# Two layer-norm scalings move from VectorE to ScalarE in a two-layer graph network kernel

## The edit

The two VectorE functions `first_scaled` and `norm_end` are gone from VectorE and are made on ScalarE as `Identity(scale * v + bias)`, with `scale = rs` and `bias = -mean * rs` for each row. GpSimd makes the bias with two more small operations per norm: `nu = 0 - mean` and `nb = nu * rs`. On ScalarE `norm_end` stands between `leaky2` and `exp1(..., 0)`, and `first_scaled` between `exp2` and `pt_high(..., 0)`.

```diff
+            def first_scaled(p):                          # on ScalarE
+                if p.there():
+                    i = p.slot(2)
+                    after(act, S["nb0"], p)
+                    for b in range(2):
+                        nc.scalar.activation(x1[:, i, b], v0[:, b], ACT.Identity, bias=nb0[:, b:b + 1],
+                                             scale=rs0[:, b:b + 1]).then_inc(S["x1"], 1)
+
+            def norm_end(q):                              # on ScalarE
...
+                after(act, S["nb2"], q)
...
+                for b in range(2):
+                    nc.scalar.activation(out_sb[:, i, b], r_sb[:, b], ACT.Identity, bias=nb2[:, b:b + 1],
+                                         scale=rs2[:, b:b + 1]).then_inc(S["out"], 1)
...
                 leaky2(t.back(4))
+                norm_end(t.back(6))
                 exp1(t.back(2), 0)
                 elu_exp(t.back(3), 2)
                 exp1(t.back(2), 1)
                 elu_exp(t.back(3), 3)
                 exp2(t.back(4))
+                first_scaled(t.back(1))
                 pt_high(t.back(2), 0)
...
-            def first_scaled(p):                          # on VectorE
...
-                        nc.vector.tensor_scalar(x1[:, i, b], v0[:, b], mv0[:, b, 0:1], rs0[:, b:b + 1],
-                                                ALU.subtract, ALU.mult).then_inc(S["x1"], 1)
...
-            def norm_end(q):                              # on VectorE
...
-                    nc.vector.tensor_scalar(out_sb[:, i, b], r_sb[:, b], mv2[:, b, 0:1], rs2[:, b:b + 1],
-                                            ALU.subtract, ALU.mult).then_inc(S["out"], 1)
...
                 row_max1(t.back(2), 1)
-                norm_end(t.back(6))
                 max2(t.back(4))
...
                 reciprocal1(t.back(2), 1)
-                first_scaled(t.back(1))
 
                 after(dve, S["out"], t.back(6), 2)
...
+            def shift(t, mv, nu, mv_s, nu_s):             # on GpSimd
+
+                if t.there():
+                    after(pool, mv_s, t)
+                    nc.gpsimd.tensor_tensor(nu[:, :], zeros[:, :, 0, 0], mv[:, :, 0], ALU.subtract).then_inc(nu_s, 1)
...
+            def offset(t, nu, rs, nb, nu_s, rs_s, nb_s):  # on GpSimd
+
+                if t.there():
+                    after(pool, nu_s, t)
+                    after(pool, rs_s, t)
+                    nc.gpsimd.tensor_tensor(nb[:, :], nu[:, :], rs[:, :], ALU.mult).then_inc(nb_s, 1)
...
+                shift(t.back(6), mv2, nu2, S["mv2"], S["nu2"])
                 scales(t.back(6), mv2, ve2, rs2, S["mv2"], S["ve2"], S["rs2"])
+                offset(t.back(6), nu2, rs2, nb2, S["nu2"], S["rs2"], S["nb2"])
...
+                shift(t.back(1), mv0, nu0, S["mv0"], S["nu0"])
                 scales(t.back(1), mv0, ve0, rs0, S["mv0"], S["ve0"], S["rs0"])
+                offset(t.back(1), nu0, rs0, nb0, S["nu0"], S["rs0"], S["nb0"])
```

More of the change, by code:

```diff
@@ L194, in graph_layers @@
         rs0, rs1, rs2 = (sb(f"rs{i}", [P, 2]) for i in range(3))
+        nu0, nu2 = (sb(f"nu{i}", [P, 2]) for i in (0, 2))
+        nb0, nb2 = (sb(f"nb{i}", [P, 2]) for i in (0, 2))
         b0_all = out_sb[:, 0, 0, :]
@@ L232, in graph_layers @@
             mask_ones ident0 ident ad0 ad1 ad2 ad3 ad_done db
-            x_hi x_lo x_db ax ax_hi ax_lo b v0 bn0 mv0 ve0 rs0 x1 x1_hi x1_lo x1b c x1t f f_sb
+            x_hi x_lo x_db ax ax_hi ax_lo b v0 bn0 mv0 nu0 ve0 rs0 nb0 x1 x1_hi x1_lo x1b c x1t f f_sb
             s1a s1b s1c s1d s1 s1t t1 z l1 lm1 mk1 nm1 e1 rc1 pn pt pt_hi pt_lo
@@ L236, in graph_layers @@
             s2a s2b s2c s2d s2 s2t t2 z2 l2 lm2 mk2 nm2 e2 rc2 pt2 pt2_hi pt2_lo o ov oe ou o_sb vb
-            tr ot_hi ot_lo d1 relu d_hi d_lo d2 yv bn1 mv1 ve1 rs1 q r bn2 mv2 ve2 rs2 out
+            tr ot_hi ot_lo d1 relu d_hi d_lo d2 yv bn1 mv1 ve1 rs1 q r bn2 mv2 nu2 ve2 rs2 nb2 out
         """.split()
@@ L764, in d_high @@
                     nc.scalar.activation(d_hi[:, :, :], d_sb[:, :, :], ACT.Copy).then_inc(S["d_hi"], 1)
+            def first_scaled(p):
[6 more added lines that the diff above has]
+            def norm_end(q):
+                if not q.there():
+                    return
+                i = q.slot(2)
+                after(act, S["nb2"], q)
+                before = q.back(2)
+                if before.there():
+                    act.wait_ge(out_s[before.slot(4)], (before.turn + before.off // 4 + 1) * 16)
+                for b in range(2):
+                    nc.scalar.activation(out_sb[:, i, b], r_sb[:, b], ACT.Identity, bias=nb2[:, b:b + 1],
+                                         scale=rs2[:, b:b + 1]).then_inc(S["out"], 1)
             def step(t):
@@ L917, in first_norm @@
                     statistics(v0, bn0, S["bn0"])
-            def first_scaled(p):
[L920 to L923, removed]
-                        nc.vector.tensor_scalar(x1[:, i, b], v0[:, b], mv0[:, b, 0:1], rs0[:, b:b + 1],
-                                                ALU.subtract, ALU.mult).then_inc(S["x1"], 1)
             def max2(q):
@@ L1044, in last_statistics @@
                     statistics(r_sb, bn2, S["bn2"])
-            def norm_end(q):
[L1047 to L1055, removed]
-                    nc.vector.tensor_scalar(out_sb[:, i, b], r_sb[:, b], mv2[:, b, 0:1], rs2[:, b:b + 1],
-                                            ALU.subtract, ALU.mult).then_inc(S["out"], 1)
             def step(t):
```

## The program it belongs to

```python
def _layernorm(x, axis=-1, eps=1e-05):
    m = jnp.mean(x, axis=axis, keepdims=True)
    v = jnp.var(x, axis=axis, keepdims=True)
    return (x - m) / jnp.sqrt(v + eps)

x = _layernorm(x + _L0_gnn_ref(x, adj, W, b))      # first norm
x = _layernorm(x + _L1_gnn_ref(x, adj, ...))       # last norm; inside _L1 a third norm with gamma and beta
return x
```

## Where the time went without the edit

| quantity | value |
|---|---|
| time, median of 3 executions | 1910.32 us (1909.86 to 1912.96) |
| span of the profiled execution, first to last instruction | 1909.8 us |
| TensorE (PE) busy | 1736.3 us, 91% |
| VectorE (DVE) busy | 1758.1 us, 92% |
| ScalarE (ACT) busy | 1431.2 us, 75% |
| GpSimd (POOL) busy | 1524.3 us, 80% |
| chain of waits that ended last | DVE 59%, PE 22%, issue 14%, ACT 3%, POOL 1% |
| mean granted TensorE clock | 0.976 of full speed |

### Its profile

One profiled execution on the slowest core, in us unless ns is written; L12 is line 12 of the kernel. 1 busy time (PEld: TensorE's weight loads), 2 busy tenths in 40 slices (PEclk: granted clock), 3 DMA queues, 4 the chain that ended last, 5 costly groups with the idle time before them and its releaser, 6 DMA issues.

```text
span 1909.8 us, 41299 instructions
## 1 busy us (share of the span) xinstructions
PE 1736.3 (91%) x13376; PEld 1638.7 (86%) x13440; DVE 1758.1 (92%) x3602; ACT 1431.2 (75%) x3849; POOL 1524.3 (80%) x2005
## 2 busy tenths in 40 slices
PE   6899998999999998998999999999998989999994
PEld 6798898888888898898888888888888988988984
DVE  3789998989989999998999989899898999999995
ACT  3687777778778777777878778778777878878772
POOL 4688887878878788787888878788787888888873
PEclk7899999999999999999999999999999999999996
DMA  4000000000000000000000000000000000000000
GB/s 157 7 12 24 23 13 24 23 13 23 23 12 23 13 23 24 12 23 24 12 24 23 16 20 23 13 23 23 12 23 23 12 23 23 12 23 13 12 12 17
DMA packets 40800, 41.90 MB, mean 22 GB/s; under 512 B 2752, under 2 KB 40384, under 8 KB 40640
## 3 DMA queue, kind: packets, MB, share of 16 engines
q1 hardware_dynamic: 40640, 39.47, 6.8%
HBM read 22.69 MB, written 16.78 MB: 21 GB/s over the span
## 4 chain that ended last, share of the span: by engine, by line
DVE 59%; PE 22%; issue 14%; ACT 3%; POOL 1%; DVEq 0%; DMA 0%; SPq 0%; POOLq 0%; ACTq 0%; another core or an unknown queue 0%
PE bank L304 7%; DVE elu L864 7%; DVE out_sb L1056 6%; DVE x L924 6%; PE bank L306 6%; PE bank L305 6%; DVE y_lo L889 5%; DVE nm L1001 4%; DVE r_sb L1030 3%; DVE oe L987 3%; DVE pt_lo L852 3%; DVE bn L894 3%; DVE att L996 2%; DVE v L913 2%; DVE g_lo L942 2%
## 5 line engine op out<-in xcount | busy, mean ns | idle before, releaser
L1151 POOL TENSOR_TENSOR h_lo<-hv,h_hi 128x512 fp32r<-128x512 f32 x256 | 338.8, 1323 | 56.3 <-ACT h_hi L648 56.2
L304 PE MATMUL bank<-y_hi,w_hi 128*128 128x256 f32 x1024 | 303.8, 297 | 72.2 <-DVE v L913 72.2
L304 PE MATMUL bank<-wo_hi,h_hi 128*128 128x258 f32 x1024 | 300.4, 293 | 0.0
L306 PE MATMUL bank<-wo_hi,h_lo 128*128 128x258 f32 x1024 | 293.9, 287 | 0.0
L305 PE MATMUL bank<-wo_lo,h_hi 128*128 128x258 f32 x1024 | 292.1, 285 | 0.0
L305 PE MATMUL bank<-y_lo,w_hi 128*128 128x256 f32 x1024 | 288.7, 282 | 0.0
L306 PE MATMUL bank<-y_hi,w_lo 128*128 128x256 f32 x1024 | 288.6, 282 | 0.0
L304 PEld LDWEIGHTS bank<-y_hi,w_hi 128*128 128x128 f32 x1024 | 194.7, 190 | 89.3 <-DVE v L913 84.5
L663 ACT ACTIVATE y_hi<-bank 128x512 fp32r<-128x512 f32 x256 | 147.2, 600 | 88.6 <-PE bank L306 85.7
L642 ACT ACTIVATE elu<-bank 128x512 f32<-128x512 f32 x256 | 153.0, 598 | 79.7 <-PE bank L306 74.8
L305 PEld LDWEIGHTS bank<-wo_lo,h_hi 128*128 128x128 f32 x1024 | 199.8, 195 | 3.3
(11 more groups left out here) (163 smaller groups left out, 6412.9 us busy)
## 6 DMA issues: line engine op xcount, KB each, us to landing
x_in<-in_x SPq DMA_DIRECT2D x64, 256.0 KB, 2.8
out_x<-out_sb SPq DMA_DIRECT2D x64, 256.0 KB, 2.9
x1b<-in_w_heads_t SPq DMA_DIRECT2D x1, 1024.0 KB, 7.6
heads_in<-in_w_heads SPq DMA_DIRECT2D x1, 1024.0 KB, 9.5
hv<-in_w_t SPq DMA_DIRECT2D x1, 512.0 KB, 5.8
hv<-in_w_out_t SPq DMA_DIRECT2D x1, 512.0 KB, 5.5
out_sb<-in_w_out_t SPq DMA_DIRECT2D x1, 512.0 KB, 6.9
elu<-in_w SPq DMA_DIRECT2D x2, 256.0 KB, 8.1
```

The source lines that it names most:

```text
L304: nc.tensor.matmul(ps, a_hi, b_hi, start=start, stop=False)
L306: return nc.tensor.matmul(ps, a_lo, b_hi, start=False, stop=stop)
L1151: nc.gpsimd.tensor_tensor(h_lo[:, hc].rearrange("p c b n -> p c (b n)"), hv[:, h % 2], plain(h_hi[:, hc]).rearrange("p c b n -> p c (b n)" ...
```

## On the chip

The kernel now needs 2.9% less time.

The changed kernel takes 1854.78 us (median of 4, 1852.21 to 1855.84) against 1911.46 us for the kernel before in the same comparison. The ratio is 0.9706, with a 95% interval of 0.9692 to 0.9720: 57 us faster, or 57 / 64 = 0.89 us a pair. The profiled execution's span is 1852.3 us, at a mean granted TensorE clock of 0.978 (0.976 before).

A forecast was written before the change was run, and what follows sets the result against it. The prediction took VectorE to bound the kernel where the change acts. Of the 264 us its scalings cost, it counted most likely 0.95 us a pair back, 64 x 0.95 = 61 us, so 1850 us, range 1808 to 1896 us.

The forecast's parts named there:

- 0.95 us a pair: Whole change: most likely gain in each of 64 pairs, counted within 0.4 to 1.4 us, making 61 us.
- the wait for v alone: TensorE waiting for v, the sum behind the first norm: 73.0 us lost to VectorE's lateness, which should go.
- VectorE bounds the stretch: Where the change acts, VectorE bounds the kernel: busy 92% of the span, 59% of the chain of waits.
- Without the last scaling v comes some 2 us sooner: Ahead of v on VectorE: with the last scaling gone, v comes some 2 us sooner and TensorE's wait goes.
- The second half gives less: At x1: ScalarE must first finish its exponentials, so x1 comes only 0.4 us sooner, at about 986.2 us.
- The copy behind x1: ScalarE's copy after x1, at 986.47 us in the kernel before, was to hardly move.
- ScalarE takes 0.84 us for two such operations: ScalarE's four added 128x256 operations: about 1.7 us a pair or 108 us, its busy share 75% becoming 80%.
- GpSimd's operations cost perhaps 1 us a pair: GpSimd gets four tiny operations for the bias in each pair, costing perhaps 1 us a pair.
- The strongest way to be slower: ScalarE, in order, stalls for the bias, delaying exponentials and copies: 77 us added, 1987 us; slower overall had chance 0.11.

## Looking back

### Why the prediction was right, and which terms were off

The forecast was 1850 us and faster; 1854.78 us was measured, ratio 0.9706. It put the gain at 0.95 us a pair, and 0.89 came out. The 0.95 was picked within 0.4 to 1.4 and not added up from terms: the wait for v alone, the one gain that the forecast priced in full, is 73 / 64 = 1.14 us a pair.

The main cause of the measured gain: VectorE, late ahead of v (the sum behind the first norm), kept TensorE waiting for 73 us, and taking the last norm's scaling off VectorE ended that wait: TensorE waited 1.2 us for v in the changed kernel. With the first scaling alone moved to ScalarE it still waited 45.5 us, and the kernel took 1875.9 us. A second cause, smaller in the changed kernel, lies ahead of v as well: GpSimd's two bias operations for the last norm delay its addition of the attention mask, and VectorE's first ELU pass in a step, which had started behind that addition, became faster. With these two operations put back behind the mask addition, so that the ELU passes took 182.9 us as against 179.0 before and 143.8 in the changed kernel, the kernel took 1865.1 us, still 48 us less than before, and TensorE waited 1.2 us for v.

Edit by edit, with the last norm first: GpSimd's two operations alone, their result unused, gave 41 us (1871.9 us), the last scaling's move on top of them 42 us more (1829.7 us), and the first scaling's move behind ScalarE's exponentials took 25 us back (1854.8 us). The worth of a part depends on this order: the faster ELU pass is worth 41 us alone and some 10 with both scalings moved.

About 25 us of the 72 that the wait for v gave back went into two other waits of TensorE: from 15.1 to 29.4 us for x1, and from 3.3 to 14.3 us for GpSimd's normalized attention rows, which the forecast did not name.

- **VectorE bounds the stretch, and the wait for v should go.** Right. VectorE's share of the chain fell from 59% to 2%. Leaving the scaling on VectorE but later in the step also ended the wait for v; it delayed the third norm's sum instead, which cost TensorE 141 us of a new wait, and the kernel took 2062.8 us.
- **Without the last scaling v comes some 2 us sooner.** Nearly right. From the start of the first ELU pass to that of v it is 6.98 us in a step before, and 5.26 us, 1.7 less, in a step of the kernel with GpSimd's bias operations behind the mask addition, where that pass is as slow as before. The changed kernel has 5.28 us, although its ELU pass is 0.81 us faster: there v starts only 0.9 us sooner behind VectorE's row maxima, because VectorE waits for ScalarE's leaky ReLU of the second layer, 49.4 us in all, and then for TensorE.
- **The second half gives less, because x1 stands behind ScalarE's exponentials.** Right, and more so than forecast. The 0.4 us expected came out as nothing: x1 was complete 8.84 us behind the row maxima against 8.78 before. The copy behind x1 hardly moved, as forecast: 8.74 against 8.65 us. Moved alone, the first scaling gained 37 us over the kernel before; on top of the last one's move it cost 25 us (1854.8 against 1829.7 us). With the first scaling put ahead of those exponentials the changed kernel took 1828.0 us, x1 was 0.96 us sooner, and TensorE's wait for it fell from 29.4 to 2.3 us.
- **ScalarE takes 0.84 us for two such operations.** Low. They took 0.60 us each, 1.09 for two that overlap. The price was taken from the feed-forward part's ReLU, which has a bias per row and reads PSUM; the new ones have a scale per row as well and read SBUF. "ScalarE: Activation LUTs" of the Trainium skill, in its section on what ACT_TABLE_LOAD costs, says that each per-partition pointer operand adds about 93 ns; here the copy of 128x256 without one has a mean of 384 ns, those with one 470 and these with two 602, so the direction agrees and the second step is larger. The first two read PSUM and the third SBUF, so the second step is not that of the operand alone.
- **GpSimd's operations cost perhaps 1 us a pair and nothing else.** This missed something. GpSimd's busy time grew by 35 us, 0.55 us a pair, and the two operations for the last norm delayed GpSimd's mask addition until VectorE's first ELU pass was ahead of it in most steps: 0.46 us for that pass in place of 1.27. With these two operations alone added to the kernel before, unused, it took 1871.9 us, 41 us less, and TensorE's wait for v fell from 73.0 to 19.9 us. In the changed kernel itself this is worth only some 10 us (1865.1 us without it, 1854.8 with it), because VectorE waits there ahead of v in any case.
- **The strongest way to be slower, ScalarE stalling for the bias.** It did not happen: its waits for it sum to 11.7 us, 10.0 of them once, at the end of the last pair.

That the total came so close is partly luck: two misses offset each other, x1's 0.4 us a pair that did not come, and the faster ELU pass, which the forecast left out. The gain within the changed kernel cannot be split exactly, because the parts do not add; the runs give each part's worth only with the others in a stated place.

### What to carry to other kernels

Ask of work that moves to another in-order engine where in that engine's list it lands: the same two scalings gave 57 us with the first behind a pair of exponentials, and 83 us with it ahead of them, the effect of GpSimd's added operations included. A gain from freeing an engine ends where its next operation waits for another engine, so follow the freed engine to its next wait before multiplying by the number of steps. And look at what a small delay on GpSimd does to VectorE's operations that run beside it: the order in which two of them start can be worth as much as the work itself.

### What the runs showed of the hardware that was not expected

- In the first ELU pass of a step, VectorE's tensor_scalar on 128x512 float32 in SBUF takes 0.46 us when it starts 0.11 us ahead of a GpSimd tensor_tensor, and 1.27 us when it starts 0.32 us behind one. It then ends 1.59 us behind that instruction's start (974.15 to 975.74), and one of those takes 1.39 us in the mean. In a step of the kernel before where it starts 0.74 us behind one, it takes 0.85 us and ends 1.59 us behind the start as well. So it seems to wait for nearly the whole GpSimd instruction. "Advanced Engine Details and Errata" of the Trainium skill, in its section on VectorE's performance modes, says that VectorE's second SBUF port is shared with GpSimd and that VectorE operations using both ports and GpSimd's block each other; the order of starts here fits that.
- The two old scalings of 128x256 took 1.0 to 1.1 us each on VectorE in the mean. Beside no GpSimd instruction, as for the last pair of the kernel before, two of them took 0.73 us together:

```profile
1906.42 0.73 DVE L1056 TENSOR_SCALAR out_sb<-r_sb,mv,rs 128x256 f32<-128x256 f32 x2 [1.08 <-POOL rs L1210]
```

At that price the two scalings would cost 64 x 2 x 0.73 = 93 us (an estimate) in place of 264, so most of what the change took off VectorE seems to have been waiting beside GpSimd. No run tested that.
- TensorE's granted clock fell to 0.50 and stayed there for at least 8 us behind a wait of 2.4 us in the kernel with the last scaling later on VectorE; the mean of the run was 0.912. The waits of up to 1.4 us for v in the kernel before did not do that. The clock fell there too, but rarely and behind other, longer waits, as behind one of 2.0 us that ended at 301.3 us (0.50 from 302 to 304 us), and its mean was 0.976. TensorE's idle time grew by 37 us from the kernel before to the one with the later scaling (173.5 to 210.8) and its busy time by 115 us, from 1736.3 to 1851.6. An estimate from the mean clocks, 1736.3 x 0.976 / 0.912 = 1858 us, is close to the second, so the lower clock seems to make the larger part of the 152 us.
